# A transformer block on one core: gated and x transposes in a PSUM bank of their own, six value buffers, chosen experts split late, and the gated copy on VectorE

## The edit

1. The transposed gated row and the transposed x rows move to bank 1 (now `B_TURN`). `transpose_gated` no longer waits for the copies of the projection, `project` no longer for the gated copy, `transpose_x` no longer for the value copy or the residual. In their place each waits for the last copies out of bank 1 (`ogt_copied`, `x_t_ok`). The waits are written with a count of what has been issued (`drained`).
2. `v_aug` has six buffers: the copy of v of row t waits for the value products of row t-6.
3. The gated copy moves from ACT to DVE, between `maxima` and `gate_outputs`.
4. From row 13 on (`Q_FREE`) the transposed q goes to bank 0, which the projections have left, and `transpose_q` no longer waits for `ut_read`.
5. The split of all eight experts leaves the loop (four ACT and four DVE instructions). Behind the routing DVE makes the high and the low part of each chosen expert from the loaded weights, and PE waits for each part by itself.
6. At t = 3 to 6 PE waits for the maxima of row t-3 and then runs four filler matmuls into bank 2, ahead of `transpose_q`.
7. Small things: the memsets of `v_aug` cover six buffers; the matmuls between the last rows go to bank 0 and wait for the last copy of q; DVE's wait for `buffers_ok` stands a few lines earlier. `UT_LATE` is 4, as `U_LATE` was, and moves nothing.

```diff
+V_BUFS = 6
...
+Q_FREE = 13
 S1_LATE, Q_LATE, U_LATE, GATED_LATE, OUT_LATE = 2, 3, 4, 5, 6
+UT_LATE = 4
...
-        B_PROJ, B_TQK, B_S1, B_S2, B_U, B_UT = 0, 1, 2, 4, 6, 7
...
+        B_PROJ, B_TURN, B_S1, B_S2, B_U, B_UT = 0, 1, 2, 4, 6, 7
...
-        ogt_p = bank[B_PROJ][:, 0:TOK]
+        ogt_p = bank[B_TURN][:, 0:TOK]
         tq2_p = bank[B_UT][:, 256:512].bitcast(F16).rearrange("c (p t) -> c p t", p=4)
+        tq2_free_p = bank[B_PROJ][:, 0:256].bitcast(F16).rearrange("c (p t) -> c p t", p=4)
...
-        x_tp_p = bank[B_U][:, 0:256].bitcast(F16).rearrange("c (s t) -> c s t", s=CHUNK)
+        x_tp_p = bank[B_TURN][:, 128:384].bitcast(F16).rearrange("c (s t) -> c s t", s=CHUNK)
...
-                if s >= 4:
-                    act.wait_ge(pv_done, s - 3)
-                nc.scalar.activation(v_aug[:, b, :, 0:HD],
+                if s >= V_BUFS:
+                    act.wait_ge(pv_done, s - V_BUFS + 1)
+                nc.scalar.activation(v_aug[:, s % V_BUFS, :, 0:HD],
                                      proj_p[:, 3 * INNER:4 * INNER].rearrange("t (h c) -> t h c", h=HEADS),
...
-            def gated(s):
-
-                b = s % 2
-                act.wait_ge(ogt_done, s + 1)
-                if s >= 2:
-                    act.wait_ge(wo_done, s - 1)
-                nc.scalar.activation(og_t[:, b, :], ogt_p, ACT.Copy).then_inc(ogt_copied, 1)
-
-            def high_w1(e):
-
-                act.wait_ge(ld["w1"], 16)
-                nc.scalar.activation(w1_split[:, 0, e:e + 2], w1_in[:, e:e + 2, :], ACT.Copy, scale=WSCALE).then_inc(w1_hi_ok, 1)
...
-                nc.vector.tensor_copy(q2_t[:, b], tq2_p).then_inc(tq2_copied, 1)
+                nc.vector.tensor_copy(q2_t[:, b], tq2_free_p if s >= Q_FREE else tq2_p).then_inc(tq2_copied, 1)
+
+            def gated(s):
+
+                b = s % 2
+                dve.wait_ge(ogt_done, s + 1)
+                if s >= 2:
+                    dve.wait_ge(wo_done, s - 1)
+                nc.vector.tensor_copy(og_t[:, b, :], ogt_p).then_inc(ogt_copied, 1)
...
-                if 0 <= t - W1_LOW_AT < EXPERTS // 2:
-                    low_w1(2 * (t - W1_LOW_AT))
                 if live(t - S1_LATE):
                     maxima(t - S1_LATE)
-                if live(t - U_LATE):
-                    gate_outputs(t - U_LATE)
+                if live(t - GATED_LATE):
+                    gated(t - GATED_LATE)
+                if live(t - UT_LATE):
+                    gate_outputs(t - UT_LATE)
...
-            dve.wait_ge(w1_split_ok, EXPERTS // 2)
+            dve.wait_ge(ld["w1"], 16)
             for j in range(2):
-                nc.vector.tensor_copy(w1_sel[:, j], w1_split[:, :, bass.ds(expert[j], 1), :].rearrange(
-                    "c l e f -> c l (e f)")).then_inc(w1_sel_ok, 1)
+                picked = w1_in[:, bass.ds(expert[j], 1), :].rearrange("c e f -> c (e f)")
+                nc.vector.tensor_scalar(w1_sel[:, j, 0, :], picked, WSCALE, None, ALU.mult).then_inc(w1_hi_ok, 1)
+                dve.wait_ge(w1_hi_ok, j + 1)
+                nc.vector.scalar_tensor_tensor(out=w1_sel[:, j, 1, :], in0=picked, scalar=WSCALE, in1=w1_sel[:, j, 0, :],
+                                               op0=ALU.mult, op1=ALU.subtract).then_inc(w1_lo_ok, 1)
...
+            issued = {"x": 0, "u": 0, "y": 0, "turned": 0, "gated": 0, "q": 0}
+
+            def drained(name, signal):
+
+                if issued[name] > 0:
+                    pe.wait_ge(signal, issued[name])
+
             def transpose_x(c):
 
                 pe.wait_ge(x_split_ok, c + 1)
-                if c > 0:
-                    pe.wait_ge(x_t_ok, c)
-                if TRANSPOSE_AT[c] > U_LATE:
-                    pe.wait_ge(u_copied, TRANSPOSE_AT[c] - U_LATE)
-                if TRANSPOSE_AT[c] > OUT_LATE:
-                    pe.wait_ge(t_ok, TRANSPOSE_AT[c] - OUT_LATE)
+                drained("x", x_t_ok)
+                drained("gated", ogt_copied)
+                issued["x"] += 1
...
-                if s > GATED_LATE:
-                    pe.wait_ge(ogt_copied, s - GATED_LATE)
...
-                if s > 0:
-                    pe.wait_ge(tq2_copied, s)
-                if s > 1:
-                    pe.wait_ge(ut_read, s - 1)
+                drained("q", tq2_copied)
+                if s < Q_FREE:
+                    drained("turned", ut_read)
+                elif s == Q_FREE:
+                    pe.wait_ge(proj_copied, ROWS)
+                issued["q"] += 1
                 for p in range(4):
-                    last = nc.tensor.transpose(tq2_p[:, p, :], pair(b, 0, p), ident16[:, :])
+                    last = nc.tensor.transpose((tq2_free_p if s >= Q_FREE else tq2_p)[:, p, :], pair(b, 0, p), ident16[:, :])
                 last.then_inc(tq2_done, 1)
...
-                pe.wait_ge(x_t_ok, sum(at <= s + U_LATE for at in TRANSPOSE_AT))
-                if s > 0:
-                    pe.wait_ge(u_copied, s)
-                if s > 2:
-                    pe.wait_ge(t_ok, s - 2)
+                drained("u", u_copied)
+                drained("y", t_ok)
+                issued["u"] += 1
...
-                pe.wait_ge(tq2_copied, min(s + 2, ROWS))
-                if s == ROWS - 1:
-                    pe.wait_ge(ut_read, s)
+                drained("turned", ut_read)
+                drained("q", tq2_copied)
+                issued["turned"] += 1
...
             def transpose_gated(s):
                 pe.wait_ge(og_ok, s + 1)
-                pe.wait_ge(proj_copied, min(s + GATED_LATE + 1, ROWS))
-                if s > 0:
-                    pe.wait_ge(ogt_copied, s)
+                drained("gated", ogt_copied)
+                drained("x", x_t_ok)
+                issued["gated"] += 1
                 nc.tensor.transpose(ogt_p, og[:, s % 4, :], ident[:, :]).then_inc(ogt_done, 1)
...
             def between_last_rows():
 
-                stay_warm(bank[B_TQK][:, 0:256], ones[:, :].bitcast(F16), 1)
+                pe.wait_ge(tq2_copied, ROWS)
+                stay_warm(bank[B_PROJ][:, 0:256], ones[:, :].bitcast(F16), 1)
...
                 if t <= 2:
                     filler(6)
+                elif t <= 6:
+                    pe.wait_ge(max_done, t - S1_LATE)
+                    filler(4, B_S1)
                 if live(t - Q_LATE):
                     transpose_q(t - Q_LATE)
                 if live(t - S1_LATE):
...
-                    if c == 0:
-                        pe.wait_ge(w1_sel_ok, j + 1)
                     if n in (2, 4):
                         pe.wait_ge(tn_t_ok, n // 2 + 2)
                     if n == 7:
                         pe.wait_ge(shares_b_ok, 1)
                     for part in range(2):
+                        if c == 0:
+                            pe.wait_ge(w1_lo_ok if part else w1_hi_ok, j + 1)
```

More of the change, by code:

```diff
@@ L59 @@
 W_COLS = 4 * INNER
-W1_HIGH_AT, W1_LOW_AT = 6, 7
 WARM_START, WARM_NORM, WARM_ROUTING = 4, 1, 5
@@ L123, in metaformer_kernel @@
         q2_t = sb("q2_t", [128, 2, 4, TOK], F16)
-        v_aug = sb("v_aug", [TOK, 4, HEADS, VCOLS])
+        v_aug = sb("v_aug", [TOK, V_BUFS, HEADS, VCOLS])
         gate = sb("gate", [TOK, 4, INNER])
@@ L170, in metaformer_kernel @@
         res = sb("res", [TOK, ROWS, DIM])
-        B_PROJ, B_TQK, B_S1, B_S2, B_U, B_UT = 0, 1, 2, 4, 6, 7
-        single = {b: ctx.enter_context(nc.psum_tensor(f"bank{b}", [128, 512], F32)) for b in (B_PROJ, B_TQK)}
+        B_PROJ, B_TURN, B_S1, B_S2, B_U, B_UT = 0, 1, 2, 4, 6, 7
+        single = {b: ctx.enter_context(nc.psum_tensor(f"bank{b}", [128, 512], F32)) for b in (B_PROJ, B_TURN)}
         pairs = {b: ctx.enter_context(nc.psum_tensor(f"banks{b}", [128, 1024], F32)) for b in (B_S1, B_S2)}
@@ L188, in metaformer_kernel @@
         y_p = bank[B_U][:, 2 * TOK:2 * TOK + DIM]
-        x_tp_p = bank[B_U][:, 0:256].bitcast(F16).rearrange("c (s t) -> c s t", s=CHUNK)
+        x_tp_p = bank[B_TURN][:, 128:384].bitcast(F16).rearrange("c (s t) -> c s t", s=CHUNK)
         tn_tp_p = [bank[B_S1 + c][:, 0:256].bitcast(F16).rearrange("c (s t) -> c s t", s=CHUNK)
                    for c in range(CHUNKS)]
-        mean_p = bank[B_TQK][0:DIM, 0:1]
+        mean_p = bank[B_TURN][0:DIM, 0:1]
         logits_p = bank[B_PROJ][0:1, 0:EXPERTS]
@@ L205, in metaformer_kernel @@
         fold_ok, w_folded, w_hi_ok, w_lo_ok = sem("fold_ok"), sem("w_folded"), sem("w_hi_ok"), sem("w_lo_ok")
-        w1_hi_ok, w1_split_ok = sem("w1_hi_ok"), sem("w1_split_ok")
+        w1_hi_ok, w1_lo_ok = sem("w1_hi_ok"), sem("w1_lo_ok")
         mv_ok, rstd_ok, centered_ok, xn_ok = sem("mv_ok"), sem("rstd_ok"), sem("centered_ok"), sem("xn_ok")
@@ L227, in metaformer_kernel @@
         shares_ok, shares_done, shares_b_ok = sem("shares_ok"), sem("shares_done"), sem("shares_b_ok")
-        w1_sel_ok, b1_sel_ok, w2_sel_ok = sem("w1_sel_ok"), sem("b1_sel_ok"), sem("w2_sel_ok")
+        b1_sel_ok, w2_sel_ok = sem("b1_sel_ok"), sem("w2_sel_ok")
```

(28 more changed lines are left out.)

7 lines of the change are left out of this document (1 added, 6 removed).

## The computation

```python
x  = x + conv(layernorm(x))               # per row of 128 tokens
#   xn = layernorm(x); q,k,v = xn @ Wq, xn @ Wk, xn @ Wv ; gates = xn @ Wg + bg
#   out = softmax(q k^T / 4) v ; out = out * sigmoid(gates) ; out @ Wo + bo
t  = x.reshape(2048, 64)
tn = layernorm(t)
w  = top2(softmax(capped(softmax(mean(tn) @ Wr + br))))   # one pair of experts
y  = sum over the two of w_e * (gelu(tn @ W1[e] + b1[e]) @ W2[e] + b2[e])
t  = t + layernorm(y + tn) * gamma + beta
```

## Where the time went without the edit

| | us |
|---|---|
| device time, median of 3 runs | 104.1 |
| the three runs | 104.01, 104.10, 105.14 |
| device time of the profiled execution | 104.83 |
| its span, first to last instruction | 103.0 |
| what lies around the span | 1.83 |

### One profiled run, no edit

One profiled execution on the slowest core, in us unless ns is written; L12 is line 12 of the kernel. 1 busy time (PEld: TensorE's weight loads), 2 busy tenths in 40 slices (PEclk: granted clock), 3 DMA queues, 4 the chain that ended last, 5 costly groups with the idle time before them and its releaser, 6 DMA issues.

```text
span 103.0 us, 2827 instructions
## 1 busy us (share of the span) xinstructions
PE 81.3 (79%) x922; PEld 53.9 (52%) x922; DVE 64.2 (62%) x237; ACT 66.6 (65%) x157; POOL 61.3 (60%) x116
## 2 busy tenths in 40 slices
PE   2979764799877789888898888889998999999200
PEld 1626432266535546554564545555886665889100
DVE  0557397974664777797666785773284632477971
ACT  4146475639698999988898894667243678445430
POOL 5731969841445463665378664553546944998960
PEclk9999996555899999999999999999996559999955
DMA  2587452358052254145522556000000000000121
GB/s 74 151 254 265 84 108 42 75 112 98 1 101 58 54 102 94 36 84 102 108 52 50 102 102 96 16 0 10 0 0 0 6 0 0 0 0 0 51 88 65
DMA packets 18716, 6.79 MB, mean 66 GB/s; under 512 B 17232, under 2 KB 18128, under 8 KB 18704
## 3 DMA queue, kind: packets, MB, share of 16 engines
q1 hardware_dynamic: 18336, 6.21, 28.3%
q10 hardware_dynamic: 368, 0.43, 1.4%
HBM read 1.91 MB, written 0.52 MB: 24 GB/s over the span
## 4 chain that ended last, share of the span: by engine, by line
PE 60%; DVE 12%; POOL 10%; issue 9%; ACT 5%; POOLq 1%; DVEq 0%; ACTq 0%
PE bank L955 10%; PE bank L926 6%; PE bank L965 6%; PE bank L1010 5%; PE banks L913 5%; PE banks L938 4%; POOL rstd L717 4%; PE bank L974 4%; PE bank L1100 4%; PE banks L1010 3%; PE bank L899 3%; PE bank L902 3%; DVE stack L511 2%; PE bank L983 2%; PE banks L1088 2%
## 5 line engine op out<-in xcount | busy, mean ns | idle before, releaser
L511 DVE TENSOR_REDUCE stack<-banks 128x8 f16<-128x1024 f32 x16 | 19.4, 1211 | 0.1
L347 ACT ACTIVATE prob<-banks 128x1024 f32<-128x1024 f32 x16 | 16.4, 1022 | 2.4 <-PE banks L938 2.0
L779 POOL TENSOR_TENSOR stack<-qkg,stack 128x256 f16<-128x256 f32 x16 | 11.0, 688 | 10.9 <-ACT qkg L326 10.7
L789 POOL TENSOR_TENSOR og<-og,rden 128x128 f32<-128x128 f32 x16 | 6.4, 403 | 14.7 <-DVE og L529 14.7
L717 POOL TENSOR_TENSOR rstd<-rstd,neg_half 128x4 f32<-128x4 f32 (+1 forms) x13 | 13.0, 998 | 1.1
L519 DVE COPY q_t<-bank 128x512 f16<-128x512 f16 x16 | 6.8, 425 | 9.3 <-PE bank L926 9.3
L955 PE MATMUL bank<-prob,v_aug 128*32 128x128 f32 x256 | 10.9, 291 | 0.2 <-ACT prob L347 0.2
L324 ACT ACTIVATE stack<-bank 128x512 f16<-128x512 f32 x16 | 9.5, 593 | 1.1 <-PE bank L902 1.1
L926 PE MATMUL bank<-ident,stack 128*128 128x128 f16 x64 | 6.8, 234 | 3.3 <-DVE stack L511 2.1
L926 PEld LDWEIGHTS bank<-ident,stack 128*128 128x128 f16 x64 | 4.4, 104 | 9.6 <-issue 5.8
L974 PE MATMUL bank<-ident,og 128*128 128x128 f32 x16 | 4.9, 306 | 5.3 <-issue 4.8
(11 more groups left out here) (121 smaller groups left out, 187.5 us busy)
## 6 DMA issues: line engine op xcount, KB each, us to landing
w_in<-in_w SPq DMA_DIRECT2D x1, 512.0 KB, 4.3
out<-res SPq DMA_DIRECT2D x3, 128.0 KB, 1.8
x_all<-in_x SPq DMA_DIRECT2D x2, 128.0 KB, 2.3
x_all<-in_x SPq DMA_DIRECT2D x1, 256.0 KB, 3.3
w_in<-in_w SPq DMA_DIRECT2D x1, 256.0 KB, 4.5
b_b<-in_b SPq DMA_DIRECT2D x1, 256.0 KB, 4.6
qk_t<-stack SPq DMA_TRANSPOSE x16, 3.1
vectors_b<-in_vectors ACTq DMA_DIRECT2D x1, 160.0 KB, 3.6
```

Source lines behind the costliest of these rows:

```text
L347: nc.scalar.activation(prob[:, s % 2], s2_both_p, ACT.Exp, scale=HD ** -0.5).then_inc(exp_done, 1)
L511: nc.vector.tensor_reduce(q[:, :, :, SHIFT], s1_both_p, AX, ALU.max, negate=True).then_inc(max_done, 1)
L779: nc.gpsimd.tensor_tensor(stack_slots(b, 2, 0), qkg[:, b, 0:2 * INNER].rearrange("t (a h c) -> t a h c", a=2, h=HEADS), stack_slots(b, 0, ...
```

## Measured

Change in run time: -4.7%.

The changed kernel takes 99.88 us (median; 99.02 to 101.45), the kernel before 104.53 beside it: a ratio of 0.9525, 95% interval 0.9421 to 0.963. The forecast of 100.4 lies 0.5 us above this median, and the range of 98.7 to 103.0 held. The profiled execution took 99.61 us with a span of 97.9, against 104.83 and 103.0. From step 8 to the value products of row 15 the granted clock was 2.4 GHz in all 14 profiles.

What follows compares the result with a forecast made beforehand. The prediction took no engine as full: PE waited 0.44 us of each 3.28 us settled step on a detour through the v copy. Its terms summed to -3.7 us, from a median of 104.1 to 100.4, range 98.7 to 103.0.

Steps and rivals of the forecast that it cites:

- The gated transpose's wait: Steps 5 to 15: PE's wait between value products and gated transpose goes, 0.44 us in each of steps 8 to 15; -5.2 us.
- the friction of 0.04 a step: Steps 8 to 15: part of the removed wait given back, 0.04 us in each of eight steps, +0.3 us.
- both links of the detour: Settled loop: PE waited for the v copy, itself held until the value products ended; 0.44 us a step.
- The moved copy: Loop, on DVE: the gated copy takes 0.23 us, delays the next instruction 0.13, and costs PE nothing.
- rival (a): Loop: a new wait on DVE, behind the gated copy, takes part of the gain; 102.0 to 103.0 us; chance 0.18.
- The x transposes: Step 7: they wait for the gated copy of step 6 instead of the residual; -0.25 us, bounds 0 to -0.5.
- The fillers: Steps 3 to 6: they lengthen the PE-DVE loop, +1.67 (steps 3, 4) and +0.87 (5, 6); less slow-clock time saves 0.8 us.
- (b): Slow stretch: the fillers bring the clock up at step 4, about 22 us, saving 2.2 us; 98.6 us; chance 0.08.
- (c): Slow stretch: the fillers lengthen it, clock at 1.2 GHz to the end of step 6; 105.6 us; chance 0.08.
- q in bank 0: Steps 16 to 18: transpose_q's wait of 0.38 us for DVE's gating goes; -0.9 us, bounds -1.1 and -0.5.
- the list of what is late next: Settled step of 2.84 us: DVE, ACT, exponentials and POOL checked for new waits on PE; DVE tightest, 0.2 us to spare.
- The late split: Behind the routing: four DVE instructions instead of two copies, +0.2 us, bounds 0 and +0.7; in the loop, nothing to gain.

Runs made afterwards that it cites:

- no_fillers: The changed kernel without the four filler matmuls at each of steps 3 to 6 and without the wait for the maxima ahead of them: 98.3 us, ratio 0.9386.
- idle_shift: The changed kernel with fillers only in PE's idle time of steps 3 and 4, plus 16 short products at the very start: 97.46 us, ratio 0.9301.
- idle_late_scores: The changed kernel with fillers only in PE's idle time of steps 3 and 4, and scores behind values and gated transpose in steps 16 and 17: 98.28 us.
- early_split: The changed kernel with the first weights of all experts split in steps 6 to 14 again, on ScalarE and VectorE: 102.16 us, ratio 0.9702.

## Afterwards

### Why the prediction was right, and where it wasn't

**The gated transpose's wait** was the right place and nearly the right size. The step fell by 0.48 us where 0.40 was taken: the friction of 0.04 a step didn't come, and PE's own 2.84 shrank to 2.79. That bank 1 and six buffers "take both links of the detour away" holds, but the text read as if both were needed for the 0.44: either alone, put into the kernel before, shortens a settled step by about 0.33.

**The moved copy** was sized at 0.23 us and took 0.28; the gating follows the output transposes all the same, so rival (a) fell. That it had to leave ScalarE was never shown by my sum, and the run with it back there shows that it hadn't to.

**The x transposes** waited 0.24 us in place of 0.51 at step 7, as taken. Step 6 became 0.34 us shorter than summed: 0.11 is a wait of `transpose_q` for the gating in before (it is there in no_fillers too), which the fillers now cover, and for the rest no single wait is found.

**The fillers:** net 1.58 us by the experiment against 1.67 + 0.87 - 0.8 = 1.74, but by misses that cancel. The four at step 3 ran at 2.4 GHz and those at step 4 at 1.2 (0.45 and 0.83 us), 0.39 less than the 1.67 of the sum; the slower VectorE instructions behind them, which no term had, brought steps 3 and 4 to 2.27 us. Step 5 was then 0.72 us shorter than without fillers (3.51 and 4.23), for 0.37 in the sum, and from P(6) to P(8) they cost nothing, for 0.43. Against before the 2.27 shows only as +1.38, as step 3 ran at 2.4 GHz in this execution: the clock fell at 18.4 us and not at 16.4. That it was low for 6.8 us in place of 10.2 the fillers didn't bring about, as no_fillers had the same 6.8. The loop between PE and DVE carried them, as the text said. Rivals (b) and (c) fell: the clock rose at 25.3 us, neither before the fillers of step 4 had run at 1.2 GHz nor after step 5. Where it never fell, as in the second profile, the start had been slow instead.

**q in bank 0** is the term that failed. It was worth what was forecast (10.82 us from P(15) to V in no_fillers, a gain of 1.30 on 12.12 with the 0.40 of step 15 in it), but in five of the eight profiles that have it (idle_late_scores, with its other order, left out) PE waited 0.7 to 1.6 us for the transfer of row 14; in after the stretch was 11.73, so 0.91 of the gain was lost. The step that failed is the list of what is late next: it counted DVE, ACT, the exponentials and POOL, and not the transposing transfer, whose largest landing time of 4.8 us (row 3) already stood in the trace of before, where nothing waited for it.

**The late split** cost 0.1 us or less in the tail where 0.2 was taken. The low parts took 0.29 us each, one while GpSimd copied the biases and one while it was idle; so the rule of the Trainium skill weighed in the prediction (SBUF — State Buffer, Who interferes with whom) doesn't show in these two, and the value from rows was the better one. In the loop it does show: L473 and L465 took 0.93 and 0.89 us in place of 0.41 and 0.42. Where the text says of the loop that there is "nothing more to gain", it failed: with the shorter step the early split cost 0.7 us from P(8) to P(15).

**The rest of the difference,** and what was luck. 0.6 us came at the start, where nothing of weight was changed: TensorE's first fillers and the fold of the weights took 3.28 and 1.12 us in place of 3.57 and 1.44, and the profiles of kernels with the change reach P(0) between 7.2 and 8.5 us (idle_shift, with its 16 products more, at 8.9), so this belongs to the execution. V to the end took 0.34 us longer in this profile and 0.14 in the second, not 0.6; with the clock low for 3.4 us behind the loop, in place of 6.8 as here and in before, it took 31.1 to 31.2 us whatever the split, so what a late clock costs the change is not shown. The sum of -3.7 stands against -5.1. Without the start (-0.60) and the late transfer (+0.91) it would be some -5.4: the settled steps, steps 3 to 7 and the tail all came out shorter than summed, and the late transfer, which the sum didn't have, brought the result nearer to it. That the first set of executions lies in the range is in part luck; the second, in whose profile that wait was shorter and the clock didn't fall before step 8, lies below it.

### What to carry to other kernels

When a loop's only gap is a detour through other engines, cut it in one place first and measure: here either of two edits alone gave seven tenths of what a settled step gained. A shorter step takes away the cover of everything that was hidden in the gap, so price each side task again by the new step, and list the largest landing time of each transfer, not the median, when you ask what is late next.

### What was not expected of the hardware

A packet of 16 KB on the instruction queue that falls into a transposing transfer stretches it from 1.4 us to as much as 2.85, and its landing from 3.1 us to as much as 5.3 (row 6 of early_split); 16 short products at the start of the program moved it to another row.

TensorE's clock at the start differs between executions of one program. In the second profile of the changed kernel (timeline) the first two projections took 0.61 and 0.63 us, and the third the 0.38 that goes with 2.4 GHz; in the first all of them took 0.38 or 0.39.

```profile
8.47 0.61 PE L889 MATMUL bank<-w_hi,x_t 128*128 128x512 f16 x1 [0.64 <-ACT x_t L315]
...
12.52 0.63 PE L889 MATMUL bank<-w_hi,x_t 128*128 128x512 f16 x1
...
14.92 0.38 PE L889 MATMUL bank<-w_hi,x_t 128*128 128x512 f16 x1 [0.54 <-ACT v_aug L332]
```

That cost it 1.1 us up to P(3) (8.37 in place of 7.25), and the 2.7 us by which the first profile was slower between P(3) and P(8), with its later fall of the clock and the slower VectorE instructions in step 4, it didn't pay.
